# A new common order for the second half of a two-attention block on one core

**Trace summary.** One profiled execution on the slowest core, in us unless ns is written; L12 is line 12 of the kernel. 1 busy time (PEld: TensorE's weight loads), 2 busy tenths in 40 slices (PEclk: granted clock), 3 DMA queues, 4 the chain that ended last, 5 costly groups with the idle time before them and its releaser, 6 DMA issues.

```text
span 616.9 us, 8823 instructions
## 1 busy us (share of the span) xinstructions
PE 488.4 (79%) x3296; PEld 285.0 (46%) x3296; DVE 329.2 (53%) x645; ACT 316.9 (51%) x622; POOL 187.2 (30%) x291
## 2 busy tenths in 40 slices
PE   1589875999999999899888887830077748999887
PEld 1476642444344434444332433410054246989877
DVE  3165985787787877778630542520156046272431
ACT  3684312676766775555766764530015935163460
POOL 2597950221212223122233332160013444030200
PEclk9998996999999999999998977985587968999999
DMA  8046763051616061601128542259300330101001
GB/s 291 34 138 196 180 144 78 1 106 20 122 39 121 2 124 45 113 1 34 37 71 179 115 78 52 61 156 210 77 1 5 68 79 1 35 1 36 18 17 35
DMA packets 31082, 48.11 MB, mean 78 GB/s; under 512 B 8832, under 2 KB 25728, under 8 KB 28928
## 3 DMA queue, kind: packets, MB, share of 16 engines
q1 hardware_dynamic: 30972, 47.54, 33.3%
q10 hardware_dynamic: 68, 0.02, 0.0%
HBM read 30.66 MB, written 12.03 MB: 69 GB/s over the span
## 4 chain that ended last, share of the span: by engine, by line
PE 58%; DVE 14%; ACT 9%; DMA 9%; issue 3%; POOL 3%; SPq 2%; ACTq 0%; DVEq 0%
PE ps L1186 11%; PE ps L1047 10%; PE ps L1156 9%; PE ps L1103 8%; PE ps L1267 8%; DVE max_a L1344 6%; PE ps L1125 4%; ACT arena_p L915 4%; DMA recip_rows<-sums 3%; PE ps L1033 2%; PE ps L1142 2%; DMA recips<-recip_rows 2%; DVE max_b L1344 2%; PE ps L1107 2%; ACT out_t L929 1%
## 5 line engine op out<-in xcount | busy, mean ns | idle before, releaser
L915 ACT ACTIVATE arena_p<-ps 128x512 f32<-128x512 f32 (+4 forms) x416 | 191.1, 542 | 121.1 <-PE ps L1156 119.9
L1344 DVE TENSOR_REDUCE max_a<-ps 128x1 f32<-128x512 f32 (+4 forms) x280 | 158.4, 618 | 57.1 <-PE ps L1103 45.1
L1103 PE MATMUL ps<-stacks 96*128 96x77 bf16 (+4 forms) x640 | 137.4, 288 | 37.3 <-DMA stacks<-qc_parts 19.5
L1156 PE MATMUL ps<-stacks 99*128 99x512 bf16 (+1 forms) x448 | 140.5, 347 | 16.8 <-DMA stacks<-shift_t 7.6
L1103 PEld LDWEIGHTS ps<-stacks 96*128 96x128 bf16 x640 | 54.9, 104 | 100.8 <-issue 40.5
L1186 PE MATMUL ps<-arena_p,v_group 128*32 128x512 f32 (+3 forms) x896 | 92.9, 527 | 0.3 <-POOL arena_p L780 0.3
L780 POOL TENSOR_SCALAR_AFFINE_SELECT arena_p<-arena_p 128x512 f32<-128x512 f32 x64 | 40.0, 636 | 161.7 <-ACT arena_p L915 161.6
L1156 PEld LDWEIGHTS ps<-stacks 99*128 99x128 bf16 x448 | 41.8, 100 | 79.5 <-ACT arena_p L915 39.0
L1344 DVE TENSOR_REDUCE max_b<-ps 128x1 f32<-128x384 f32 (+3 forms) x88 | 52.8, 634 | 22.7 <-PE ps L1107 22.3
L1047 PE MATMUL ps<-wf2r,hid_r 128*128 128x256 f32 x384 | 47.2, 284 | 4.9 <-DVE hid_r L1447 3.8
L989 ACT ACTIVATE hid_r<-ps,col 128x512 fp32r<-128x512 f32 x32 | 22.1, 689 | 55.1 <-PE ps L1267 52.3
(11 more groups left out here) (79 smaller groups left out, 525.3 us busy)
## 6 DMA issues: line engine op xcount, KB each, us to landing
arena_h<-out_t SPq DMA_DIRECT2D x16, 256.0 KB, 4.3
recips<-recip_rows SPq DMA_DIRECT2D x8, 512.0 KB
q_parts<-parts SPq DMA_DIRECT2D x8, 384.0 KB, 2.7
k_parts<-parts SPq DMA_DIRECT2D x8, 384.0 KB, 2.7
qc_parts<-parts SPq DMA_DIRECT2D x8, 384.0 KB, 3.0
stacks<-qc_parts SPq DMA_DIRECT2D x8, 384.0 KB, 8.1
stacks<-q_parts SPq DMA_DIRECT2D x7, 384.0 KB, 5.1
stacks<-k_parts SPq DMA_DIRECT2D x7, 384.0 KB, 7.6
```

Of the source, the lines that this page charges most:

```text
L915: nc.scalar.activation(probs[0:a.kp, a.probs_slot(g, ui), h, k * BANK:k * BANK + width], ps[0:a.kp, unit % S_BANKS, 0:width], ACT.Exp, sca ...
L1103: ins = nc.tensor.matmul(m_bank(use)[:, o:o + w], q_stack[0:ROWS, slot, h, t * P:(t + 1) * P], k_self[0:ROWS, slot, h, s0:s0 + w] if a.cau ...
L1156: ins = nc.tensor.matmul(ps[:, unit % S_BANKS, lo - k * BANK:hi - k * BANK], k_rows(a, ROWS_S, g, h, i * P), q_stack[:, a.slots[g % a.nb], ...
L1344: nc.vector.tensor_reduce(dst, m_bank(use)[:, 0:nh * w].rearrange("p (h w) -> p h w", h=nh), AX.X, ALU.max).then_inc(use_read, 1)
```

**Timings so far.**

| what | value |
|---|---|
| median of 3 runs | 619.19 us (617.29 to 621.19) |
| the profiled execution, its own time | 618.87 us |
| its span in the trace | 616.9 us |
| TensorE busy | 488.4 us (79%) |
| VectorE busy | 329.2 us (53%) |
| ScalarE busy | 316.9 us (51%) |
| GpSimd busy | 187.2 us (30%) |

**Computes.**

```python
xn1 = _ln(x, g1, be1)
x = x + (_mha(xn1, xn1, Wq_s, bq_s, Wk_s, bk_s, Wv_s, bv_s, causal=True) @ W1 + b1)
xn2 = _ln(x, g2, be2)
x = x + (_mha(xn2, encoder_out, Wq_c, bq_c, Wk_c, bk_c, Wv_c, bv_c, causal=False) @ W2 + b2)
xn3 = _ln(x, g3, be3)
return x + jax.nn.relu(xn3 @ Wf1 + bf1) @ Wf2 + bf2
# in _mha: scores = q @ k / scale with scale = 16 ** -0.5; softmax; attn @ v
```

**Patch.** The starts of the cross-attention groups keep their nominal times, but for small shifts of groups 2 and 3. Batch 1's W1 rows (n = 2, 3) follow each other at once, their norms, turns and query projections come earlier, and the biases of n = 2, 3 (xs plus b2) later. The stacks of groups 4 and 5 are loaded first, once their own half of the query parts is stored; then group 3's reciprocals are stored; then the stacks of 6 and 7 are loaded, with the spread between them. Batch 0's last division, the W2 rows and norms of n = 0, 1 and the load of the first feed-forward weights ("raw") come later. Behind the list, the low half of the first normed chunk is made ahead of a division and a reciprocal.

```diff
-    crossed = [END + CROSS_US * g + (END_GAP if g >= NG // B else 0.0) for g in range(NG)]
+    crossed = [END + t for t in (0.0, 6.5, 13.5, 20.1, 58.0, 64.5, 71.0, 77.5)]
...
-        if g % 2 and g < NG - 3:
+        if g == 1:
             add(nxt + 1.6 * CROSS_US, "inverted", CROSS, g)
             add(nxt + 1.62 * CROSS_US, "stored", CROSS, g)
             add(nxt + 1.64 * CROSS_US, "spread", CROSS, g)
             add(nxt + 2.9 * CROSS_US, "divided", CROSS, g)
+    add(END + 51.9, "inverted", CROSS, 3)
+    add(END + 52.0, "stored", CROSS, 3)
+    add(END + 56.0, "spread", CROSS, 3)
+    add(END + 63.0, "divided", CROSS, 3)
...
-    for n, t in enumerate([5.2 * SELF_US, 5.8 * SELF_US, END + 17.0, END + 20.0]):
+    for n, t in enumerate([5.2 * SELF_US, 5.8 * SELF_US, END + 17.0, END + 17.1]):
         for half in range(2):
-            add(t + 1.5 * half, "rows", SELF, n, half)
-        add(t + 6.0, "norm", SELF, n)
-    for n, t in enumerate([6.25 * SELF_US, 6.6 * SELF_US, END + 24.5, END + 28.0]):
+            add(t + (1.5 if n < 2 else 0.05) * half, "rows", SELF, n, half)
+        add((t + 6.0, t + 6.0, END + 18.0, END + 19.0)[n], "norm", SELF, n)
+    for n, t in enumerate([6.25 * SELF_US, 6.6 * SELF_US, END + 21.0, END + 23.0]):
...
-    for n, t in enumerate([END + 9.0, END + 13.0, END + 33.0, END + 37.0]):
+    for n, t in enumerate([END + 9.0, END + 13.0, END + 72.0, END + 72.5]):
         add(t, "bias", SELF, n)
...
-    for g in range(NG // B, NG):
-        add(END + 35.5 + 0.1 * g, "load", CROSS, g)
-    w2 = END + 47.0
+    for g, t in zip(range(NG // B, NG), (31.5, 31.6, 53.5, 56.5)):
+        add(END + t, "load", CROSS, g)
+    w2 = END + 66.0
...
-    add(END + 34.5, "raw", SELF, 0)
+    add(END + 59.0, "raw", SELF, 0)
...
-                        wait_parts(U_QC + NCH if what[0] < NG // B else U_H)
+                        if what[0] < NG // B:
+                            wait_parts(U_QC + NCH)
+                        else:
+                            for n in range(NCH // 2, NCH):
+                                u = U_QC + 2 * n + what[0] % (NG // B) // 2
+                                sp.wait_ge(parts_out[u % 4], parts_landed(u))
                         load_stacks(a, *what)
...
+            xn_low_half(0)
             divide_heads(CROSS, NG - 3)
             invert_sums(CROSS, NG - 1)
-            xn_low_half(0)
```

More of the change, by code:

```diff
@@ L276, in order @@
     return kept, uses
-END_GAP = 32.0
 STREAM, RING = order()
```

**Outcome.** Change in run time: -2.8%.

The kernel after took 601.68 us (598.90 to 603.29, 4 runs) against 618.36 us (617.29 to 621.19, 4 runs) before: ratio 0.972, 95% interval 0.969 to 0.976. That is 16.7 us less. The profiled execution took 602.21 us, its span is 600.3 us. In the last series of the kernel before, one of eleven runs took 644.39 us at a granted clock of 0.807, against 0.919 to 0.930 in the other ten, and is left out of the ratio there.

What follows compares the result with a forecast made beforehand. No engine was taken as full between the last self-attention head group and feed-forward: TensorE waits on one chain, 48.7 us in three long waits. Terms -17 - 12 - 7 + 5 = -31 us gave 588 us, range 576 to 602.

Steps and rivals of the forecast that it cites:

- A late division and early maxima: TensorE's 20.8 us wait behind VectorE at batch 0's last division: groups 4 and 5 worked on while reciprocal rows travel, -17 us.
- GpSimd's queue: Two bias additions and weight halves ahead of the first W2 norm, ScalarE's exponentials behind it: 11.9 us work, about +5 us.
- freeing the reciprocal store: Group 3's reciprocal store, 13.78 us behind twelve stack transfers, would have only two of the four groups' transfers ahead; within -17 us.
- The stack wait shrinks by 12 us: TensorE's 18.1 us wait for the stacks of groups 4 to 7 was to shrink by about 12 us.
- 3.8 us of shorter waits: The rest of the 20.8 us wait, returning as shorter waits for the shift rows and for groups 6 and 7.
- Earlier rows and projection, and one bias fewer between query parts: Batch 1's output rows and query projection earlier, no 2.72 us bias addition on GpSimd between query parts; within the 12 us.
- The low half ahead: Low half of the normed input made before division and reciprocal: about 7 of 9.8 us before the first feed-forward matmul.
- The feed-forward stage itself stays as it is: The feed-forward stage, behind the changed stretch, was to stay as it is.

**Why the prediction was right in direction and too large.**

The kernel went from 618.36 to 601.68 us, 16.7 us less; forecast was 588 us, 31 us less, with a range from 576 to 602 that just holds the median (the slowest of the four runs, 603.29 us, lies outside). The main cause of the gain is the order on VectorE and TensorE. Before, VectorE stood idle for 31.17 us at batch 0's last division; for the last 19 of them batch 1's first score products lay ready for it, and TensorE waited 20.8 us behind it. With the division and the W2 rows put back to their old times, everything else as after the change, the kernel took 607.54 us; with them late it took 601.68 us, and with the stacks loaded together 594.57 instead of 607.52 us. In that last pair of kernels the division comes at nearly the same time, 438.68 and 439.65 us, so it is what stands behind it that counts. That order is worth 7.4 us net in this kernel (gains of 16.7 and 9.3 us over their runs of before) and 13.0 us where the stack loads don't disturb it.

- **A late division and early maxima, forecast -17 us.** The mechanism was right: the 20.8 us wait is gone, and with the stacks loaded together the order was worth 13.0 us. The cost of GpSimd's queue (below) is already taken off in that: TensorE's longest wait behind ScalarE was 8.0 us in the new order and 0.3 us in the old. It was forecast at -17 and +5, so the two together are -12 forecast and -13.0 measured. It did not come from freeing the reciprocal store: with the division 15.8 us sooner (430.01 instead of 445.78 us) the kernel was slower. The store itself behaved as forecast. It took 13.78 us behind twelve transfers before, and 1.5 us after the change, issued at 423.95 us, when the six transfers ahead of it had landed. The Trainium skill, "DMA: Bandwidth & Descriptors", section "Queues, rings and completion order", says that each DMA engine consumes descriptors in ring order; these two durations agree. Only nobody needed it sooner.
- **The stack wait shrinks by 12 us. This is the step that failed.** Its first piece fell by 5.6 us only (18.1 to 12.5), and three new pieces of 2.0, 8.65 and 3.32 us brought the sum to 26.4 us. The four reasons given for the 12 us (earlier rows and projection, a bias addition fewer, a load that waits for half of the query parts only, no weight load beside it) were worth 5.6 us of this wait, and the pairs added nothing to that: with all four stacks loaded at once the first piece is 12.7 us. The later load of groups 6 and 7 was to come back as part of 3.8 us of shorter waits (20.8 less 17); its two pieces, 8.65 and 3.32, are 12.0 us. In TensorE's list group 6's first products stand ahead of group 4's scores, and SyncE issued group 6's transfers only at 427.35, behind group 4's shift, though those of groups 4 and 5 had landed at 421.41. So group 4's first score began at 435.80. With all four loaded at once the kernel took 594.57 us, and the stretch from the first transfer to the feed-forward stage fell from 73.2 to 67.7 us: the two pairs cost about 5 us. With the old order they changed nothing (607.54 against 607.52 us).
- **Earlier rows and projection, and one bias fewer between query parts.** With the stacks together and the old order for the division the kernel was 9.3 us faster than before; 5.3 of these belong to the low half (last point), which leaves about 4 us of the 12 forecast for the stack wait. TensorE's last query projection to the first stack transfer took 9.6 us before (406.17 to 415.79) and 6.2 us after (403.51 to 409.70), so most of it may lie there; from the first transfer to group 4's first product it took 8.4 us before and 7.3 us after. No run took the pieces apart.
- **GpSimd's queue gives back 5 us.** Confirmed in cause and size. ScalarE waited 5.43 us for the W2 norm behind the weight halves and two bias additions. With only the biases moved to where GpSimd idles, the weight halves left in place, the wait was gone, the stretch was 5.4 us shorter, and the kernel took 593.10 us.
- **The low half ahead, forecast -7 us.** Alone, in the kernel before, it took 5.3 us off (610.88 against 616.20). The 9.8 us wait did fall to 2.3 us. "The feed-forward stage itself stays as it is" did not hold: it went from 115.6 us (501.3 to 616.9) to 117.4 us (482.9 to 600.3).

Where the missing 14 us are: the order and GpSimd's queue gave 13.0 us for 12 forecast, the low half 5.3 for 7. The stack step gave about 4 for 12, and the pairs took some 5 of that away again. So some 13 of the 14 us lie in the stack step. The 4 us, and with them this account, come by subtraction and not from a run of their own.

What stays open: group 4's shift was issued by 427.24 us and its first score began at 435.80; with the stacks together VectorE lost 7.11 us at a reciprocal in the same place. A kernel that lets scores start ahead of both was not tried, nor one with the stacks together and the biases early.

**What to carry to other kernels.**

In a list that several engines walk in order, an operation whose input arrives late holds all that stands behind it, ready or not: put the work that is ready ahead of it, and judge a queued DMA by who needs it next, not by how long it takes. Splitting a load in two did nothing for the first half here (its wait was 12.5 us split and 12.7 us whole) and delayed the second; look up what stands behind the second half's first use in every engine's list. After reordering, walk each idle engine's list too: two cheap additions on GpSimd, busy for 32% of the span, cost over 5 us because a norm stood behind them.

**What the runs showed of the hardware.**

VectorE's division of 128x1024 values, 1.21 us at 445.78 us, took 5.58 us at 485.03 us in the kernel after. GpSimd was running a subtraction of two arrays in SBUF at that moment. The timelines of the kernel after, GpSimd and then VectorE:

```profile
484.90 4.63 POOL L746 TENSOR_TENSOR wf2r<-arena_v,wf2r 128x2048 fp32r<-128x2048 f32 x1
```

```profile
485.03 5.58 DVE L1388 TENSOR_TENSOR arena_h<-arena_h,recips 128x1024 f32<-128x1024 f32 x1 [2.24 <-DMA recips<-recip_rows]
```

The division starts 0.13 us behind GpSimd's subtraction and ends 1.08 us after it ends (489.53 and 490.61), as if it had begun only then. The Trainium skill, "SBUF — State Buffer", section "Who interferes with whom", says that a VectorE instruction with two inputs in SBUF contends with a GpSimd instruction that reads SBUF, and that the port pair they share is an exclusive lock; the trace agrees. The profile counts the blocked time as busy. It is why the hidden layer's low halves began 4.4 us late (5.58 less 1.21), and, by my reading, part of what the feed-forward stage gave back.

TensorE's granted clock in the kernel after was 1.00 from 403 to 406 us, 0.65 from 406 to 409 and 0.50, that is 1.2 GHz, from 409 on; TensorE did nothing from 404.5 to 416.95. It was still 0.50 from the first product of group 4 to the first score, where TensorE was busy for 6.52 of 18.80 us, and on to 447 us; at 447 to 450 it was 0.86, and from 450 to 455, with TensorE busy throughout, 1.00. The first of these stretches (length, busy time of TensorE, its weight loads, VectorE, ScalarE and GpSimd with counts, granted clock, DMA share, GB/s):

```profile
417.00:435.80 18.80, 6.52 (x77) 5.04 (x78) 7.64 (x20) 0.00 (x0) 1.22 (x5) 0.50 0.62 114
```

Of the first ten score matmuls (435.80 to 448.8 us) the median took 626 ns; the shortest, behind 448 us, took 379 ns. So the first scores behind the hole ran at the lower clock that the idle time ahead of them had left. The first scores of the kernel before took as long (0.61 to 0.63 us each at 467 to 470 us, granted clock 0.50), so this is not new with the change.
